# Moving the issue of the expert weight loads from behind the first cross-attention scores to behind the context projections

### What does this kernel compute?

```python
# self-attention, 16 heads of 8, with positional encoding, then layernorm
x = x + pe; q, k, v = x@wq+bq, x@wk+bk, x@wv+bv
h = softmax(q k^T / sqrt(8)) v @ wo + bo + x
x = layernorm(x0 + (layernorm(h) * gamma + beta))
# cross-attention to 77 context rows: only the 32 highest scores of each row count
Q, K, V = x@Wq.T+bq, ctx@Wk.T+bk, ctx@Wv.T+bv
w = softmax(top_k(Q K^T / sqrt(8), 32));  x = layernorm(x + (w V) @ Wo.T + bo)
# mixture of 8 experts, top 2 of softmax(x@wg), hidden size 512
out = sum_e comb[:, e] * ((silu(x@w1[e]) * (x@w3[e])) @ w2[e])
return layernorm(x + out)
```

### What does the change do?

The five issues of `load_experts()` on ScalarE's queue move forward in ScalarE's program: from the end of "tail_scores" of unit 0 to the end of "prep_project" of unit 0, right behind the context copies. Nothing else changes.

```diff
                             copy(kq_p[:, w, 1, :], kq_r[:, w, :]).then_inc(s["kq_mid"], 1)
                         if x.is_unit(0):
                             context()
+                            load_experts()
                     elif name == "turn_max":
...
                             copy(Sc[:, x.par, 4 * n:4 * n + 4, :], src).then_inc(s["sc_done"], 1)
-                        if x.is_unit(0):
-                            load_experts()
                     elif name == "first_max":
```

### What does the profiler show before the change?

How to read it: one execution, slowest core, us unless ns; L and a number is a source line. 1 busy time by engine, 2 the same in 40 slices (tenths; PEclk the granted TensorE clock), 3 DMA queues, 4 the chain that set the end, 5 groups by cost and what they waited for, 6 DMA issues and landing times. The chain is left out here.

```text
span 922.4 us, 15407 instructions
## 1 busy us (share of the span) xinstructions
PE 735.7 (80%) x4590; PEld 503.1 (55%) x4590; DVE 690.5 (75%) x3925; ACT 471.9 (51%) x922; POOL 312.7 (34%) x302
## 2 busy tenths in 40 slices
PE   3499623588898886988899796988898798789797
PEld 2034312334676464755666374755666476568685
DVE  4477299489977998579977997689958995895300
ACT  3056612248355853468355854377246745644543
POOL 6001214013432354242432263342423254433353
PEclk9579856659999899889999999989899999889999
DMA  5500355300010027000010035000010001000000
GB/s 176 135 2 7 88 245 147 65 2 7 1 35 2 8 74 161 1 14 2 2 34 2 16 101 126 2 13 1 2 35 1 8 1 35 1 6 1 6 1 6
DMA packets 23725, 36.25 MB, mean 39 GB/s; under 512 B 2399, under 2 KB 21779, under 8 KB 22035
## 3 DMA queue, kind: packets, MB, share of 16 engines
q1 hardware_dynamic: 22923, 28.98, 12.3%
q10 hardware_dynamic: 720, 6.30, 1.7%
HBM read 25.45 MB, written 9.62 MB: 38 GB/s over the span
## 5 line engine op out<-in xcount | busy, mean ns | idle before, releaser
L1052 POOL TENSOR_TENSOR hh<-xe_mem 128x512 f32<-128x512 f32 x128 | 164.2, 1284 | 295.0 <-ACT xe_mem L818 284.1
L1120 DVE TENSOR_REDUCE nmax<-bank 128x1 f32<-128x512 f32 x256 | 165.7, 683 | 78.7 <-PE bank L673 78.2
L1175 DVE MATCH_REPLACE8 Sc<-top_next,Sc 128x77 f32<-128x77 f32 x768 | 161.0, 223 | 0.0
L818 ACT ACTIVATE xe_mem<-bank 128x512 f32<-128x512 f32 x128 | 76.3, 596 | 154.3 <-PE bank L797 154.2
L803 PE MATMUL bank<-hh,w_sb 128*128 128x256 f32 x512 | 138.0, 393 | 9.4 <-POOL hh L1052 9.3
L797 PE MATMUL bank<-x2T,w_sb 128*128 128x256 f32 x512 | 138.6, 394 | 1.4 <-ACT xeT L818 1.4
L797 PE MATMUL bank<-xeT,w_sb 128*128 128x256 f32 x512 | 136.7, 390 | 0.0
L673 PE MATMUL bank<-KS,QS 96*128 96x512 bf16 x256 | 107.5, 446 | 27.9 <-DMA QS<-parts_q 23.3
L870 ACT ACTIVATE pool_mem<-bank 128x512 f32<-128x512 f32 x192 | 105.9, 625 | 32.2 <-PE bank L689 26.8
L1180 DVE MAX8 top_next<-Sc 128x8 f32<-128x77 f32 x768 | 116.2, 224 | 0.0
L803 PEld LDWEIGHTS bank<-hh,w_sb 128*128 128x128 f32 x512 | 97.6, 196 | 32.7 <-POOL hh L1052 14.6
(11 more groups left out here) (135 smaller groups left out, 930.4 us busy)
## 6 DMA issues: line engine op xcount, KB each, us to landing
w_sb<-in_w ACTq DMA_DIRECT2D x3, 2048.0 KB, 13.5
parts_k<-kq_p SPq DMA_DIRECT2D x12, 384.0 KB, 2.8
KS<-parts_k SPq DMA_DIRECT2D x12, 384.0 KB
QS<-parts_q SPq DMA_DIRECT2D x12, 384.0 KB
pool_mem<-parts_qc SPq DMA_DIRECT2D x21, 192.0 KB
parts_q<-kq_p SPq DMA_DIRECT2D x12, 128.0 KB, 1.8
parts_qc<-qc_p SPq DMA_DIRECT2D x24, 64.0 KB, 1.6
pool_mem<-in_x SPq DMA_DIRECT2D x4, 256.0 KB, 3.0
```

The costliest lines, as they stand in the source:

```text
L818: return nc.scalar.activation(out, in_, ACT.Identity, **more)
L1052: tt(hh[:, i % 2, :], sg[:, i % 2, :], h3s[:, i % 2, :], ALU.mult).then_inc(s["hidden_done"], 1)
L1120: v.tensor_reduce(nmax[:, g, j, t:t + 1], ring[place % RING][:, :], AX.X, ALU.max, negate=True).then_inc(s["maxed"], 1)
L1175: v.match_replace(tile, top, tile, TAKEN).then_inc(s["select_step"], 1)
```

### How long did it take before?

| | |
|---|---|
| time, median of 3 (lowest to highest) | 926.04 us (925.47 to 926.53) |
| time of the profiled execution, and its span | 925.47 us, 922.4 us |
| TensorE busy / VectorE busy | 735.7 us (80%) / 690.5 us (75%) |
| ScalarE busy / GpSimd busy | 471.9 us (51%) / 312.7 us (34%) |
| mean granted TensorE clock | 0.891 |
| transfers of the SyncE queue | 22,923 packets, 28.98 MB |
| transfers of the ScalarE queue | 720 packets, 6.30 MB |

### What was expected?

The prediction took one chain of transfers, the KS and QS loads, to bound the first 35 us. It summed 926 plus 15 for their delay less 0 for what is taken away to 941 us, range 935 to 945.

### Faster or slower?

New time over old: 1.0062, so slower.

| | before | after |
|---|---|---|
| time, median of 6 | 926.28 us (925.47 to 928.88) | 934.15 us (929.07 to 937.25) |
| ratio to before, 95% interval | | 1.0062 (1.0035 to 1.0089) |
| profiled execution, its span | 925.47 us, 922.4 us | 932.72 us, 930.3 us |
| mean granted TensorE clock | 0.891 | 0.883 |

The predicted time was 941 us, with 935 to 945 as the range. The ratio of 1.0062 would be 5.7 us of 926.28 (3.2 to 8.2), the two medians differ by 7.9. The table has six of 14 runs of the changed kernel; the median of the 14 is 932.5 us, 6.2 more than before. Ratios are taken over fast runs alone, and one run of all, of 932.27 us in the second experiment, was slow.

A forecast was written before the change was run, and what follows sets the result against it.

The forecast's parts named there:

- held up by nearly the whole weight load: First 35 us: KS and QS wait behind the weights, 15.8 us less up to a quarter of 12 us, 13 to 16.
- The step that failed: At the start, small KS and QS packets wait behind big weight packets, as loads taking 14.8 and 15.1 us did at 115.
- all that follows hangs on KS and QS: After the start: everything later shifts with the landing of KS and QS, so their 15 us delay reaches the total time.
- The strongest way to the other side: At the start, KS and QS keep pace, weights fill idle time: under 1 us shift, 925 us; chance within 0.2%: 0.04.
- what is taken away: At 110 to 130 us: ending GpSimd's 13.9 us wait for x and pe gains 0, as TensorE waits for VectorE.
- slower, and from the start alone: Whole kernel: 15 us lost in the first 35 us, 0 gained later; chance of slower by over 0.2%: 0.93.

The follow-up runs named there:

- the second experiment: Changed kernel with only the wait for the context-key saves and the three KcS loads moved behind unit 0's second row-maxima transfer; 925.04 us, ratio 0.9986 to the kernel before.

### Why was the prediction wrong, and where it was right?

**The main cause of the slower time.** The early weight load holds up the three saves of the split context keys, the last transfers in SyncE's queue at the start: they took 29.4 us to land instead of 14.8. SyncE waits for them, in program order, ahead of issuing the first row maxima of the self-attention. So these left at 54.60 us instead of 48.18, and TensorE's exp matmuls began at 59.94 us instead of 51.56. With the wait, and the loads of the context keys (KcS) behind it, moved past the row maxima, and the weights still early, the kernel took 925.04 us against 925.04 for the kernel before on the same chip (ratio 0.9986, 0.9955 to 1.0017), while the saves still took 28.9 us. So it is shown that the late saves cost time only through this wait and the loads behind it. The two were not moved apart. By the trace the row maxima left 6.4 us late, 1.1 us after the first load of KcS, and most of that is the wait; another 2.0 us passed between their issue and the exp matmuls, with the packets of KcS ahead of them, and that this is the reason was not tested.

The Trainium skill, "DMA: Bandwidth & Descriptors", section "Anatomy of one DMA — SWDGE (gpsimd) path", says that the transfer engines never wait on semaphores and that the issuing sequencer does so before dispatch. The section is on transfers that GpSimd issues; SyncE's queue behaves so here: the row maxima, complete at 48.7 us, were not issued before 54.60.

**Wrong: KS and QS, the keys and queries that the first scores need, are held up by nearly the whole weight load, 13 to 16 us.** The first score matmul moved by 0.56 us, of which 0.35 us is a later issue. The step that failed was carrying over to this stretch what the loads of x and of its positional encoding pe had shown, 14.8 and 15.1 us to land beside the weights. The two stretches differ in two ways.

The first is the order of issues. The loads of x and pe were issued when big weight packets already ran. Here the two small loads, iota and wg, went ahead of the weights in ScalarE's queue. They took 8.0 and 14.8 us to land beside KS and QS, and that queue moved only 1.05 MB from 24 to 36 us. With the two small loads put behind the weights, the first score matmul came at 45.89 us, 10.4 us later than in the kernel before. I had read the five issues as 6.3 MB and not as a queue with two slow small transfers at its head.

The second is the size of the packets, and it was read from the traces but not tested alone. The prediction gave KS and QS packets of 1 KB; the trace has 48 packets for 0.59 MB, 12 KB each on average, where those of x and pe have 0.5 KB. Even with the weights first, KS and QS kept moving beside them, 0.99 MB against 1.67 MB in 12 us, which fits a term of 10.4 us there instead of 13 to 16.

The saves are the transfers for which the step would have held: packets of 0.6 KB, as many as the weights moved (100 and 101 from 36 to 40 us), and 29.4 us to land instead of 14.8. That is 14.6 us more, the size that was forecast for KS and QS.

The Trainium skill, "DMA: Bandwidth & Descriptors", section "Queues, rings and completion order", says that each engine takes turns between the queues packet by packet and takes the descriptors of one queue in order. The traces fit: the saves and the weights move 100 and 101 packets in the same 4 us, a 4 KB load takes 14.8 us beside KS and QS, and the queue that has big packets at its head moves 1.67 MB in the 12 us where it otherwise moves 1.05.

**Wrong: all that follows hangs on KS and QS.** It hangs on the row maxima too, and these on every wait ahead of them in SyncE's program. The prediction names neither the saves nor the wait for them, whose margin was 9 us (KcS loads issued by 39.23 us, row maxima at 48.18). With w1 alone early, the KcS loads left at 43.50 us, inside the margin, and the kernel took 926.66 us (ratio 1.0008).

**The strongest way to the other side**, that KS and QS keep their pace, the weights fill only idle time and the kernel takes 925 us, was half right. The start moved by under 1 us and the transfer engines went from 0.75 to 0.99 busy, but only because two small loads stood first, and not because packets of 1 KB hold their own. The time of 925 us did not follow, because the saves behind KS and QS in the same queue did not keep their pace.

**Right: what is taken away, the delay of x and pe at 110 to 130 us, is worth nothing.** GpSimd's wait of 13.89 us for x and pe is gone, and TensorE takes the result still behind VectorE's selection, 7.2 us later than before, the same lag as that of the transpose ahead of it.

**Right: slower, and from the start alone.** The direction came true by another path than the one forecast, through a wait that the prediction did not have, and in that there was luck: with 2 MB early instead of 6 the same wait cost nothing. In the two profiled executions the lag of the changed kernel is 8.4 us at the first exp matmul, 7.2 at 143 us and 7.9 at the end. In between it falls to 3.3 us at the second output store (414.39 against 411.10) and grows again; such moves lie within the spread of one kernel's runs (929.07 to 937.25 us) and were not traced.

### What carries over to other kernels?

When a load moves into another stretch, list every transfer in flight there with the size of its packets, and for each the first wait on it in the issuing engine's program and what is issued behind that wait. What the load costs is the delay of that transfer less the margin of its wait: here 15.3 us less 9 us for 6 MB, and nothing for 2 MB, whose delay was 5.4 us. In a queue that is walked in order, a wait for something needed much later (KcS, first read at 107.6 us in the kernel before) belongs behind the issues that are needed at once.

### What did the runs show that was not expected?

Two loads of 4 KB each in pieces of 32 bytes, at the head of a queue, held 6.3 MB behind them back: the first score matmul came 9.9 us earlier with them first (36.01 against 45.89 us). Between the two orders the time hardly changed (934.15 and 934.5 us, ratios to before 1.0062 and 1.0092, intervals that overlap). With the small loads first the row maxima were complete at 48.7 us and stood behind SyncE's wait until 54.60; with the weights first they were complete only at 58.6 us, when that wait was over, and left at 58.63. The later of the two delays counts, not their sum.

Two queues that each moved 100 packets in 4 us moved 1.59 MB and 0.06 MB. So a transfer in packets of 0.6 KB landed 14.6 us later beside the 6 MB, and one in packets of 12 KB at most 10.4 us later, even when the weights went first. That the size of the packets makes this difference is read from the traces; no run changed it alone.
